# Attention keys one fp16 element further right in SBUF, and their second copy loaded by SyncE

**Trace summary.** One profiled execution on the slowest core, in us unless ns is written; L12 is line 12 of the kernel. 1 busy time (PEld: TensorE's weight loads), 2 busy tenths in 40 slices (PEclk: granted clock), 3 DMA queues, 4 the chain that ended last, 5 costly groups with the idle time before them and its releaser, 6 DMA issues. The chain is left out here.

```text
span 1120.3 us, 36473 instructions
## 1 busy us (share of the span) xinstructions
PE 1047.4 (93%) x11665; PEld 918.3 (82%) x11665; DVE 727.8 (65%) x2578; ACT 750.2 (67%) x1777; POOL 721.7 (64%) x781
## 2 busy tenths in 40 slices
PE   4899888999999989997899999999999999999995
PEld 2566668999999977886788888888888888888984
DVE  7888878999999966888776444444444444443441
ACT  3566678999999975666675655655655655656852
POOL 6423346777777752777778877666666666666565
PEclk9999999999999999998899999999999999999998
DMA  6988999989888837998766454334334344443522
GB/s 175 279 253 243 280 243 225 230 209 228 202 215 222 209 101 258 287 301 276 262 196 143 71 90 60 45 55 60 45 55 59 46 56 59 84 93 50 126 26 34
DMA packets 189928, 172.22 MB, mean 154 GB/s; under 512 B 75118, under 2 KB 170390, under 8 KB 189394
## 3 DMA queue, kind: packets, MB, share of 16 engines
q1 hardware_dynamic: 148578, 127.76, 43.0%
q0 software_dynamic: 21952, 31.15, 15.6%
q10 hardware_dynamic: 19264, 11.59, 4.6%
HBM read 94.61 MB, written 63.58 MB: 141 GB/s over the span
## 5 line engine op out<-in xcount | busy, mean ns | idle before, releaser
L1562 ACT ACTIVATE c_xn<-ce_ps,keep_b 128x256 f16<-128x256 f32 x392 | 202.3, 516 | 208.8 <-PE ce_ps L1404 203.9
L1893 DVE TENSOR_TENSOR c_x<-c_xt,c_xn 128x256 f16<-128x256 f32 x424 | 183.2, 435 | 154.9 <-ACT c_xt L1562 134.0
L1418 PE MATMUL ce_ps<-w2s,c_xn 128*128 x1696 | 282.2, 272 | 0.0
L1418 PE MATMUL ce_ps<-w2s,c_x 128*128 x848 | 231.1, 273 | 0.0
L995 POOL TENSOR_TENSOR b_p<-b_s,b_p 128x392 f16<-128x392 f32 x196 | 179.0, 934 | 74.4 <-DVE b_p L876 67.7
L1404 PE MATMUL ce_ps<-o_a_attn,w1s 128*128 128x256 f16 x1968 | 222.6, 273 | 1.9 <-DVE c_x L1893 1.8
L1404 PEld LDWEIGHTS ce_ps<-o_a_attn,w1s 128*128 x1968 | 185.8, 98 | 32.0 <-issue 3.4
L1562 ACT ACTIVATE c_xt<-ce_ps,keep_b 128x256 f32<-128x256 f32 x392 | 204.7, 522 | 0.0
L1418 PEld LDWEIGHTS ce_ps<-w2s,c_xn 128*128 128x128 f16 x1696 | 164.1, 98 | 21.9
L1606 POOL DMA_INDIRECT out<-c_xs,o_a_attn x90 | 147.6, 1640 | 49.3 <-issue 20.0
L936 ACT ACTIVATE b_s<-h_o_hi,b_neg_max 128x196 f32<-128x196 f32 x392 | 167.6, 485 | 0.1
(11 more groups left out here) (195 smaller groups left out, 1718.0 us busy)
## 6 DMA issues: line engine op xcount, KB each, us to landing
h_v<-v_rows SPq DMA_DIRECT2D x98, 199.1 KB
a_w_in<-in_w SPq DMA_DIRECT2D x16, 512.0 KB, 5.9
c_w_in<-in_w SPq DMA_DIRECT2D x16, 512.0 KB, 4.7
v_rows<-h_v_sb SPq DMA_DIRECT2D x14, 455.0 KB, 4.9
a_x<-in_x SPq DMA_DIRECT2D x14, 448.0 KB, 3.9
qk_hi<-h_o_hi SPq DMA_DIRECT2D x14, 448.0 KB, 4.0
qk_lo<-h_o_lo SPq DMA_DIRECT2D x14, 448.0 KB, 4.8
attn<-o_a_attn ACTq DMA_DIRECT2D x194, 32.0 KB, 3.8
```

What stands on the lines that cost most here:

```text
L1418: mm = pe.matmul(ps_y[:, s, h * C:(h + 1) * C], g[:, s, hc, h * 128:(h + 1) * 128], w2s[:, bass.ds(experts[h], 1), w, a:a + C].rearrange(" ...
L1562: last = act.activation(dst, ps_h[:, hc % 4, 0:ST], ACT.Gelu, bias=b1_sb[:, bass.ds(e * HC + hc, 1)], scale=1.0 / WSCALE)
L1893: dve.tensor_tensor(g_lo[:, s, hc, :], gf[:, hc % 4, :], g_hi[:, s, hc, :], ALU.subtract).then_inc(gs_ok, 1)
```

**Starting point.**

- time before, median of 3 runs: 1124.26 us (1122.42 to 1125.38)
- the profiled execution's own time: 1122.18 us
- its span in the trace: 1120.3 us
- TensorE matmul busy: 1047.4 us, 93% of the span
- VectorE busy: 727.8 us, 65%
- ScalarE busy: 750.2 us, 67%
- GpSimd busy: 721.7 us, 64%
- mean granted TensorE clock: 0.983 of full speed
- first and last score matmul start (L781): 157.9 and 404.7 us

**Reference program.**

```python
B, C, H, W = x.shape                      # 2, 256, 56, 56
d = C // NH                               # 8 heads of 32
q = qkv[0] * scale
k = qkv[1]
...
kw = k[:, :, ri[:, :, None, None], ci[None, None, :, :], :]   # 7x7 windows of keys
attn = jnp.einsum('bnhwd,bnhiwjd->bnhwij', q, kw)
attn = attn + bias[None]
a = jax.nn.softmax(attn.reshape(B, NH, H, W, K * K), axis=-1)
...
out = jnp.einsum('bnhwij,bnhiwjd->bnhwd', a, vw)
```

**Patch.** Each head's row of `k1` and `k2` grows from 784 to 786 elements, and keys and masks are written from element 1 on instead of element 0. The view that the score matmuls read moves with them, so it begins at 1, 6, 14, 22, 30, 38 or 43. The two loads of `k2` per image and band leave ScalarE; SyncE issues them behind the loads of `k1` and ahead of the queries. The semaphore `qk_used2`, which ScalarE waited for, is no longer raised.

```diff
+KO, KW = 1, KR * W + 2
...
-        "k1": sb("k1", [128, 2, HP, KR * W], F16),
-        "k2": sb("k2", [96, 2, HP, KR * W], F16),
+        "k1": sb("k1", [128, 2, HP, KW], F16),
+        "k2": sb("k2", [96, 2, HP, KW], F16),
...
-            queue.dma_start(ht["k1"][row:row + 32, s, :, :], k_part(src, s, r0, h)).then_inc(done, 16)
+            queue.dma_start(ht["k1"][row:row + 32, s, :, KO:KO + KR * W], k_part(src, s, r0, h)).then_inc(done, 16)
...
-    queue.dma_start(ht["k2"][32 * h:32 * h + 32, s, :, :], k_part(qk_hi, s, r0, h)).then_inc(done, 16)
+    queue.dma_start(ht["k2"][32 * h:32 * h + 32, s, :, KO:KO + KR * W], k_part(qk_hi, s, r0, h)).then_inc(done, 16)
...
-    queue.dma_start(ht["k2"][64:96, s], k_mask[cls].rearrange("p (a n) -> p a n", a=1).to_broadcast([32, HP, KR * W])
+    queue.dma_start(ht["k2"][64:96, s, :, KO:KO + KR * W], k_mask[cls].rearrange("p (a n) -> p a n", a=1).to_broadcast([32, HP, KR * W])
...
                     load_keys(sp, ht, qk_hi, qk_lo, s, r0, band_in[s])
+                    for h in range(2):
+                        load_keys_again(sp, ht, qk_hi, s, r0, h, band_in[s])
                     load_queries(sp, ht, qk_hi, qk_lo, s, r, band_in[s])
...
-                                           k[0:rows, s, hp, :].rearrange("p (r w) -> p r w", w=W
+                                           k[0:rows, s, hp, KO:KO + KR * W].rearrange("p (r w) -> p r w", w=W
...
-                            values(va, (qk_used, qk_used2) if band_done else ())
+                            values(va, (qk_used,) if band_done else ())
...
-                        if k == 0 and not first:
-                            act.wait_ge(qk_used2, 2)
-                            act.sem_inc(qk_used2, -2)
-                        if k == SPS and not last:
-                            act.wait_ge(qk_used2, 1)
-                        if k in (0, 2):
-                            load_keys_again(act, ht, qk_hi, 1, r0, k // 2, band_in[1])
-                        if k in (SPS, SPS + 2) and not last:
-                            load_keys_again(act, ht, qk_hi, 0, r0_next, (k - SPS) // 2, band_in[0])
```

**Outcome.** The kernel needs nearly the same time, 0.5% more.

| | before | after |
|---|---|---|
| time, median | 1124.32 us (4 runs, 1122.42 to 1125.38) | 1129.50 us (4 runs, 1129.10 to 1131.04) |
| the profiled execution's own time | 1122.18 us | 1129.10 us |
| its span | 1120.3 us | 1127.3 us |
| first to last of VectorE's casts (98 in both) | 161.31 to 408.29, 246.98 us | 162.10 to 415.48, 253.38 us |

The ratio is 1.005, with a 95% interval of 1.0032 to 1.0068: the change made the kernel slower by half a per cent. The attention stage is 6.4 us longer, which is nearly all of the 7.0 us between the two spans. A trace shows one execution; the medians lie 5.2 us apart.

What follows compares the result with a forecast made beforehand. VectorE's casts, 2.50 us per two steps, were taken to pace attention; of 5.9 us off TensorE and some 2.9 us off ScalarE, only 1 us of 1124.26 was counted, giving 1123.2 us, range 1119.0 to 1127.0.

Steps and rivals of the forecast that it cites:

- Little of this lies on the path: Attention stage: VectorE's casts stay 2.50 us apart, so little of TensorE's 5.9 us and ScalarE's 2.9 us shortens the kernel.
- merely waits: Steady attention steps with already short scores: TensorE was said to wait, with 1.38 us between two starts (351.57 to 352.95).
- The 0.07 us a step: Score matmuls in attention: even starts take 0.53 us instead of 0.60, saving TensorE 5.9 us over 84 steps on balance.
- ScalarE's loads: Attention stage: losing its key loads frees ScalarE of 2.1 us idle in 180 us, some 2.9 us over the stage.
- the other side: Slower outcome, chance 0.17: transfers two bytes off lengthen; doubled, DMA share 0.84 becomes 1.15, stage grows 15%, about 1160 us.
- gain of 1 us: Attention stage: what remains is recovery after hiccups, estimated at 1 us of 1124.26.

**Why the prediction was wrong.**

The measured time, 1129.50 us, lies above the range that was given (1119.0 to 1127.0), and on the other side of the forecast.

**The main cause.** The keys' new place, two bytes off a 4-byte word, makes their transfers heavier, and the first two bands of attention, where the DMA engines are full, pay for it: by the starts of VectorE's casts they take 79.9 us instead of 73.6, which is 6.3 of the 7.0 us between the two traces (the medians of all runs lie 5.2 us apart). Shifted alone, with the second copy of the keys still loaded by ScalarE, the kernel shows nearly the same first two bands (79.5 us) and a ratio to the kernel before of 1.0027 (1.0013 to 1.0041). With the loads moved to SyncE alone they take 73.9 us, and the ratio is 0.9992 (0.9976 to 1.0008). With the loads moved and the rows lengthened to 786 elements but written from element 0, so that heads begin on 4-byte words, they take 75.8 us, and the ratio is 0.9980 (0.9961 to 0.9998). The whole change measured 1.005 (1.0032 to 1.0068), but was timed apart from the shift alone; whether the moved loads add to the harm of the offset is not settled.

**How the offset costs time.** In a steady band the DMA share goes from 0.85 to 0.90 by the shift alone, and from 0.88 to 0.95 where the loads are moved as well, for the same bytes. In 160 to 200 us, where the engines are full, the kernels with the offset moved 191 to 202 GB/s at shares of 0.95 to 1.00, and those without it 221 to 252 at 0.97 to 1.05 (the view's shares can go above 1).

TensorE then stands still in the first passes through its code: 8.17 us in five stops instead of 3.19 us in three, partly in the midst of a group of transposes that has no wait, each stop ending 0.9 to 2.1 us after a 16 KB packet of the instruction queue has landed. The trace puts these stops down to no wait that it shows; such stops of 0.4 us or more make 6.95 us with the shift alone and 1.16 us with the loads moved alone (beside a stop of 1.99 us put down to the wait for values). In the changed kernel the packets ahead of the first three stops come 10 and 9 us apart, with the shift alone 10.5 and 8, in the kernel before 8 and 8, and with the loads moved alone the first three packets come 5 and 6.5 us apart. No such packet moves between 240 and 360 us, when the bands run through code already passed, and there the changed kernel keeps its 35.46 us a band at a share of 0.95. In the second band, another first pass through code, such packets moved in the kernel before at a share of 0.88 (200 to 235 us) without a stop of 0.4 us; after the change the share is 0.95 and two of the five stops lie there. In the last band the program runs through code of its own again and such packets move, but the DMA share there is 0.71 before and 0.73 after; TensorE has no such stop of 0.4 us or more, and the band's casts, first to last, take 31.95 and 31.98 us. That the stops are waits for instructions is argued from these places and times, and not shown by a run. The Trainium skill, "Runtime: NRT & Kernel Launch", section "Instruction fetch mechanics", says that each sequencer drives a DMA queue of its own to fetch 16 KiB blocks and that crossing into a new one is mostly hidden; the trace agrees with the block size, and if the stops are waits for such blocks, the fetch was not hidden here.

That the load on the DMA engines is the link was tested from both sides. With the offset kept and 1.4 MB of loads left out of the first band, the first two bands fell from 79.9 to 74.95 us (one run). With 3.5 MB of aligned copies put into the first band of the kernel before, that band grew by 8.9 us, but through late values (one stop of 5.18 us), while the instruction packets came about when they had before. Smaller amounts told less: 1.2 MB of aligned copies more made the kernel 0.3% slower (1.0030, 1.0013 to 1.0046) with no longer stops, and 430 KB less in the changed kernel left its first two bands at 79.75 us in the profiled execution, while the median came down to a ratio of 1.0012 (0.9994 to 1.0031). So a backlog costs time with or without the offset; why with the offset it shows as stops behind instruction packets stays open. Late packets alone do not explain it: with the 1.4 MB left out the first two still came 9.5 us apart, and the stop behind the second was 0.55 us.

**After one stop the clock fell too.** In the changed kernel TensorE stood 1.89 us up to 195.63, and in 196 to 198 us, by the windows of after, its granted clock was 0.50, the lower of its two levels (1.2 and 2.4 GHz); in that stretch it was 1.00 before the change. From one group of products with the values to the next it then took 2.06 us (195.63 to 197.69), where a step of the steady bands takes 1.25. This does not single out the offset: with the loads moved alone the clock was also 0.50 in 194 to 196 us, after a wait of 1.99 us for values, and that first band took 38.30 us. The window of after:

```profile
196.00:198.00 2.00, 2.00 (x26) 1.91 (x24) 0.88 (x6) 0.06 (x1) 0.68 (x1) 0.50 0.69 231
```

**"Little of this lies on the path": nothing speaks against it, but it was not tested.** VectorE's casts were said to come every 2.50 us whatever the scores take. They come every 2.50 us after the change as well, and the third and fourth bands take 35.45 to 35.49 us in the kernel before, the changed one and both of its halves; but with the change the time of the scores did not fall, as the next paragraph shows. That TensorE "merely waits" for 1.38 us between two short steps is not in the trace: in 351.2 to 353.7 us it was busy for 2.47 of 2.50 us, and the steps on either side of the 1.38 us took 1.19 and 1.18.

**The 0.07 us a step: a relief that never came.** The prediction read that a view which begins at an even element takes 0.53 us for four score matmuls instead of 0.60, and counted 5.9 us less for TensorE. The changed kernel takes 0.56 to 0.59 us in the five columns that became even, and the two that became odd went from 0.53 or 0.54 to between 0.59 and 0.63; the score matmuls' busy time in 235 to 377 us is 65.19 us, where it was 65.27. With the views made even in the kernel before, and no transfer touched, the five columns still take 0.58 to 0.62 us and the time is the same (ratio 0.9999, 0.9975 to 1.0023). So parity alone was the wrong reading of the two columns, and whether a relief for TensorE would have bought time was not tested.

**ScalarE's loads: gone, and worth nothing.** Its idle time at the copy out of PSUM, put down to nothing the trace shows, fell from 2.1 to 0.2 us in 180 us as forecast. The kernel with the loads moved alone is no faster. The Trainium skill, "DMA: Bandwidth & Descriptors", section "Issuing engines are not separate DMA queues", says that DMAs started by different engines run on the same 16 DMA engines, and that another issuer saves only the issue time; this run agrees, 1126.10 us against 1125.70.

**The step that failed: the other side was priced as a whole stage or nothing.** The prediction did name longer transfers as the strongest way to a slower kernel, at a chance of 0.17 for any slower outcome, but asked only whether the DMA share of a steady stretch, 0.84, would go past 1 for the whole stage (a doubling of the keys' transfers, 1160 us). The lengthening was far smaller than a doubling: the keys are a third of the bytes (8.6 of 25.5 MB in 240 to 360 us, not the 37% of the prediction), some 0.29 of the share, and a rise of 0.05 to 0.07 makes them longer by about a fifth, an estimate. The steady share went to 0.94, under 1, and the steady bands bore it. The first band had no such room: its share was 0.97 before the change, in a stretch that the sum left out, and 5.25 us were lost there and 1.03 in the second band. The sum held nothing for this, only its gain of 1 us.

**What to carry to other kernels.**

Before a tile is shifted by one 16-bit element for an engine's sake, ask what writes it: here a start two bytes off a 4-byte word cost 0.05 to 0.07 of the DMA engines' time, and a start on a 4-byte word cost nothing. Read the DMA share in every part of a stage, the first pass through a loop's code above all, because instruction packets moved through the same engines then and not in the steady bands; a steady share of 0.84 said nothing of a stretch at 0.97. And where two shapes of one instruction differ in time, test the supposed reason by itself, as the even views did here, before it carries a sum.

**What the runs showed of the hardware that was not expected.**

- In the first two bands instruction packets of 16 KB took 0.9 to 1.5 us of a DMA engine each, and TensorE stopped at three places of the first band already in the kernel before, for 3.19 us in all.
- The moving operand's start matters to a score matmul in another way than odd or even. Four matmuls took 0.53 to 0.55 us with views beginning at bytes 0 and 84 of a row, 0.56 to 0.59 us at bytes 12, 28, 44, 60 and 76, 0.58 to 0.62 us at 8, 24, 40, 56 and 72, 0.59 to 0.62 us at 10, 26, 42, 58 and 74, and 0.59 to 0.63 us at 2 and 86. With the longer rows and no offset, bytes 0 and 84 took 0.53 to 0.58 us. (The bytes are counted from the start of a head's keys; heads lie 1568 bytes apart, with the offset 1572, so that with the offset the places differ from head to head by 4 bytes.)
- The same loads issued by SyncE instead of ScalarE showed a DMA share of 0.88 instead of 0.85 in a steady band, without any effect on the time.
